# Moving the second writing of the empty rows from SyncE's queue to ScalarE's

### Which function is being tuned?

```python
x = h                                        # (8, 512, 128)
x = x + attn_a(layernorm(x), Wqvk, Wo)       # 16 heads of 8, causal
x = x + ffn(layernorm(x), gate_w, gate_b, w1, b1, w2, b2)
x = x + attn_b(layernorm(x), Wq, bq, Wdown, bdown, Wup, bup, Wout, bout)
x = x + ffn(layernorm(x), gate_w, gate_b, w1, b1, w2, b2)

def attn_b(x, ...):                          # heads attend to heads inside a token
    att = jnp.einsum('bthd,btgd->bthg', rope(q), rope(k)) / jnp.sqrt(8.0)
    att = jax.nn.softmax(att, axis=-1)
    out = jnp.einsum('bthg,btgd->bthd', att, v)
    return out.reshape(B, T, D) @ Wout + bout

def ffn(x, ...):                             # 24 experts, 2 for each token
    topk_val, topk_idx = lax.top_k(x @ gate_w + gate_b, 2)
    combine = jnp.sum(one_hot(topk_idx, 24) * softmax(topk_val)[..., None], axis=-2)
    h = gelu(jnp.einsum('bsd,edf->besf', x, w1) + b1)
    y = jnp.einsum('besf,efd->besd', h, w2) + b2
    return jnp.einsum('bse,besd->bsd', combine, y) + x
```

### What does the change do?

The second writing is taken out of SyncE's loop over the fetches. ScalarE issues it, one quarter at the end of its slot of tiles 0, 6, 12 and 18, behind a wait for the refilled `XI`. The same transfers are issued, with the same semaphores.

```diff
+EMPTY_AT = (0, 6, 12, 18)
...
-        def empty_rows(sp, ph, c):
+        def empty_rows(eng, ph, c):
...
-                sp.dma_start(places[e:e + 6, c * chunk:(c + 1) * chunk, :].rearrange("e (p a) w -> p e (a w)", p=P),
+                eng.dma_start(places[e:e + 6, c * chunk:(c + 1) * chunk, :].rearrange("e (p a) w -> p e (a w)", p=P),
                              XI[:, :, :].rearrange("p a w -> p (a w)").unsqueeze(1).broadcast_to([P, 6, STEP * ROW_W])
                              ).then_inc(f_empty[c], 16)
...
             for g in range(GROUPS):
                 fetch(sp, ph, g, 0)
                 if ph == 0:
                     fetch(sp, ph, g, 1)
-                    if 1 <= g <= GROUPS // 2:
-                        sp.wait_ge(f_refill, 2)
-                        empty_rows(sp, 1, g - 1)
...
+            def slot_end(T, s, g):
+                slot(T, s, g)
+                if T in EMPTY_AT:
+                    act.wait_ge(f_refill, 2)
+                    empty_rows(act, 1, EMPTY_AT.index(T))
+
             normalize(0, 0, 0)
-            over_eights(slot)
+            over_eights(slot_end)
```

More of the change, by code:

```diff
@@ L411, in empty_rows @@
             if c == GROUPS // 2 - 1:
-                sp.dma_start(places[:, TOKENS:REGION, :].rearrange("e p w -> p e w")[:, 0:NE],
+                eng.dma_start(places[:, TOKENS:REGION, :].rearrange("e p w -> p e w")[:, 0:NE],
                              XI[:, 0:1, :].broadcast_to([P, NE, ROW_W])).then_inc(f_empty[c], 16)
                 if ph == 0:
-                    sp.dma_start(rows_in[DUMMY:DUMMY + P, :], XI[:, 0, :]).then_inc(f_empty[c], 16)
+                    eng.dma_start(rows_in[DUMMY:DUMMY + P, :], XI[:, 0, :]).then_inc(f_empty[c], 16)
         def emptied(eng, ph, c):
```

### What did one profiled run look like?

The page is one execution under the profiler, slowest core; times in us unless marked ns, Lnnn a source line. Parts: engine busy times, 40 slices in busy tenths (PEclk is TensorE's granted clock), DMA queues, the critical chain, the costliest instruction groups (busy, mean ns, idle before and its releaser), DMA issues.

```text
span 1265.0 us, 28863 instructions
## 1 busy us (share of the span) xinstructions
PE 1006.5 (80%) x9560; PEld 786.2 (62%) x9560; DVE 745.7 (59%) x2060; ACT 700.4 (55%) x2110; POOL 757.4 (60%) x1122
## 2 busy tenths in 40 slices
PE   2798988888989872999995668888888734999991
PEld 0455554545545531999994356666666633999991
DVE  1477776777677842444443276678987742444444
ACT  1377866767667651555552445666666532555650
POOL 6754455656565235556564567679998653655661
PEclk9799999999899995999997678889988966999995
DMA  7999960000000002666665999950000003666667
GB/s 261 390 388 389 331 256 12 11 10 12 10 16 13 8 18 79 179 197 205 190 203 187 383 390 392 398 106 14 12 17 19 18 30 112 194 197 198 202 177 199
DMA packets 121849, 203.15 MB, mean 161 GB/s; under 512 B 13280, under 2 KB 67224, under 8 KB 121574
## 3 DMA queue, kind: packets, MB, share of 16 engines
q1 hardware_dynamic: 107750, 182.25, 43.7%
q0 software_dynamic: 9728, 16.95, 3.9%
q10 hardware_dynamic: 4224, 2.10, 0.6%
HBM read 76.72 MB, written 127.65 MB: 162 GB/s over the span
## 4 chain that ended last, share of the span: by engine, by line
PE 33%; POOL 24%; issue 18%; DVE 12%; SPq 5%; ACT 4%; DMA 3%; POOLq 1%; another core or an unknown queue 0%; ACTq 0%; DVEq 0%
POOL rows_out L781 13%; PE bank L983 7%; PE bank L1365 4%; PE bank L1326 4%; PE bank L1286 3%; SPq L408 3%; POOL SETTLE L780 3%; DMA PT<-rows_out 2%; PE bank L1307 2%; PE bank L1281 2%; POOL rows_in L637 2%; SPq L718 2%; DVE NMP L1521 2%; PE bank L1344 2%; PE bank L520 1%
## 5 line engine op out<-in xcount | busy, mean ns | idle before, releaser
L806 ACT ACTIVATE QT<-bank,B 128x128 f32<-128x128 f32 x704 | 201.1, 368 | 182.1 <-PE bank L829 104.8
L1464 ACT ACTIVATE PT<-bank 128x512 f32<-128x512 f32 x320 | 187.6, 602 | 76.0 <-PE bank L1307 73.4
L781 POOL DMA_INDIRECT rows_out<-Y,XI x176 | 174.7, 993 | 89.7 <-POOL SETTLE L780 82.0
L829 PE MATMUL bank<-XIT,PT 128*128 128x128 f32 x1408 | 192.5, 281 | 2.1 <-DVE XIT L882 1.7
L840 PE MATMUL bank<-W,QT 128*128 x1408 | 186.9, 276 | 1.3 <-ACT QT L806 1.3
L924 POOL TENSOR_TENSOR PT<-PT 128x512 f32<-128x512 f32 x128 | 157.2, 1261 | 34.7 <-ACT PT L1026 34.4
L829 PEld LDWEIGHTS bank<-XIT,PT 128*128 128x128 f32 x1408 | 174.2, 195 | 4.5 <-DVE XIT L882 2.5
L840 PEld LDWEIGHTS bank<-W,QT 128*128 128x128 f32 x1408 | 171.9, 193 | 1.6 <-issue 1.6
L637 POOL DMA_INDIRECT rows_in<-XG,POS x128 | 126.8, 991 | 49.8 <-issue 36.3
L1326 PE MATMUL bank<-KT,QT 48*128 48x384 bf16 (+3 forms) x512 | 122.8, 310 | 7.6 <-DVE NMP L1521 2.3
L1519 DVE TENSOR_REDUCE PX<-bank 128x4 f32<-128x512 f32 x128 | 88.2, 691 | 65.4 <-PE bank L1307 64.6
(11 more groups left out here) (195 smaller groups left out, 2059.7 us busy)
## 6 DMA issues: line engine op xcount, KB each, us to landing
rows_in<-XI SPq DMA_DIRECT2D x32, 3120.0 KB, 29.8
PT<-in_w_dram SPq DMA_DIRECT2D x176, 256.0 KB
XI<-rows_in SPq DMA_DIRECT2D x176, 65.0 KB
W<-in_w2pack_dram SPq DMA_DIRECT2D x4, 1536.0 KB, 14.8
PT<-rows_out SPq DMA_DIRECT2D x24, 256.0 KB, 6.4
rows_in<-XI SPq DMA_DIRECT2D x2, 1560.0 KB, 30.3
rows_out<-Y,XI POOLq DMA_INDIRECT x176
X<-in_h_dram SPq DMA_DIRECT2D x8, 256.0 KB, 5.1
```

Source lines behind the costliest of these rows:

```text
L781: pool.indirect_dma_start(out=rows_out, out_offset=bass.IndirectOffsetOnAxis(ap=XI_I[:, u, D + 1:D + 2], axis=0), in_=Y[:, u % 4, :], in_o ...
L806: a = act.activation(HT[:, u % 2, c, :], psH[u % 2][:, c * P:(c + 1) * P], ACT.Gelu, bias=B1[:, bass.ds(e * FC + c, 1)])
L829: mm = pe.matmul(psH[u % 2][:, c * P:(c + 1) * P], W1[:, u, c * P:(c + 1) * P], XIT[:, u % 2, :], start=True, stop=True)
L1464: act.activation(PT[:, m % PT_SLOTS, :], psB[m % 2][:, :], ACT.Exp, scale=float(D) ** -0.5).then_inc(exp_done, 1)
```

### What were the times without the change?

| what | value |
|---|---|
| time, median of 3 | 1273.44 us (1270.99 to 1274.96) |
| profiled execution: its time, its span | 1266.81 us, 1265.0 us |
| busy over the span: PE, DVE, ACT, POOL | 80%, 59%, 55%, 60% |
| DMA rate at 690 to 720, 720 to 750 us | 385, 403 GB/s |
| DMA rate at 840 to 870 us | 19 GB/s |
| chain of waits, 600 to 900 us: empty rows (L408), fetches (L718) on SyncE's queue | 12.1%, 7.5% |

### Did it help?

New time over old: 1.032, so slower.

| what | before | after |
|---|---|---|
| time, median | 1272.22 us (10 runs, 1268.51 to 1276.26) | 1312.94 us (9 runs, 1308.95 to 1317.24) |
| ratio to before, 95% interval | | 1.032 [1.0297, 1.0344] |
| span of the profiled execution | 1265.0 us | 1313.6 us |

The change made the kernel slower by 41 us. The two profiled executions lie 48.6 us apart, a little more than the medians; 42.5 us of that lie between the exponentials of tile 0 and those of tile 31 of the second attention (298.18 us before, 340.67 us after). Ratios here compare the means of fast runs without the profiled one, so those of the experiments differ a little from the quotients of the medians beside them.

What follows compares the result with a forecast made beforehand. ScalarE's in-order stream, with little room, was to set the loss: holds of 10 + 9 + 9 + 14 = 42 us, less 15 us gain and a few more made up, about +24 us, giving 1297 us, range 1260 to 1320.

Steps and rivals of the forecast that it cites:

- The gain: ScalarE's exponentials of tiles 2 and 6, second attention: waits of 13.23 and 2.21 us go as fetches land early, 15 us.
- The mechanism of the loss: ScalarE's in-order stream in the second attention: an issue waits for room in its queue, holding ScalarE as SyncE was held.
- The length of the holds: ScalarE issuing empty rows: held 15.0 us at tiles 0, 6 and 12, about 20 us at tile 18 with a fifth write.
- how much of a hold reaches the end: Second attention: others run on about one tile, so holds cost 8 to 10 us, the last 14, 42 us in all.
- lateness made up before the next: Second attention, tiles between holds: some lateness is recovered before the next hold, taking a few more us off the loss.
- The slack of 9.61 - 7.29 = 2.3 us a tile: ScalarE's rounds: 7.29 us where nothing else stops them, the next 9.61 us, so 2.3 us a tile makes up lateness.

### Why was the prediction right in its direction and too low in its size?

The main cause of the measured outcome: ScalarE's instruction stream stands still while it issues four large DMAs in a row, at the ends of tiles 0, 6, 12 and 18. The exponentials of the tiles behind wait 51.3 us for it, and all of that goes into the attention's time. With the same writes released at the same moments but issued by SyncE, behind the fetches that are needed early, the kernel took 1261.88 us, 0.982 of before, where the changed kernel took 1.032; between tile 0 and tile 31 that is 283.4 us instead of 340.7. The gain of the change, 14.8 us on the same count, takes only a part of these 57.3 us back, and tile 0 to 31 came out 42.5 us longer than before.

- **The gain came out at the predicted size, in part by luck.** The prediction took 15 us for ScalarE's waits at tiles 2 and 6, which it put down to GpSimd's waits on fetches that stood behind the empty rows in SyncE's queue. Those waits of GpSimd, 13.82 and 3.32 us before, are gone after the change. With the holds also gone (the writes issued by SyncE behind the early fetches), tile 0 to 31 took 283.38 us against 298.18 before: 14.8 us. But that is the balance of two other amounts. Up to tile 18 that kernel was 24.6 us ahead (153.4 us against 178.0), for the rounds right behind the two waits (a round runs from the exponentials of one tile to those of the next) became shorter as well: tile 2 to 3 took 10.08 us before and 7.30 there, tile 6 to 8 took 19.87 and 14.61. From tile 18 on it fell 9.8 us back.
- **The mechanism of the loss was right.** The prediction read off SyncE's issues (0.99, 0.55, 5.43, 8.05 us) that an issue waits for room in its queue, and that ScalarE would be held in the same way. It was: 0.38, 0.57, 4.34 and 8.96 us at tile 12. With one transfer a tile on the same queue of ScalarE, each issue took at most 0.42 us, and the kernel took 1258.42 us, 0.986 of before.
- **The length of the holds was somewhat too high.** The prediction had 15 us three times and 20 us at tile 18, 65 us in all; the issues took 14.5, 12.1, 14.3 and 14.2 us, 55 us in all, for the fifth, smaller transfer added only 1.48 us.
- **The step that failed was how much of a hold reaches the end.** The prediction let the others run on for about a tile, so that a hold would cost 8 to 10 us, the last one 14, 42 us in all, and took off more for lateness made up before the next. In place of 42 us less a few, the holds cost 340.67 - 283.38 = 57.3 us, more than the 51.3 us of waits themselves. Running on saved nothing: at tile 6 TensorE had work until 779 us, five microseconds into the hold, and then waited 11.58 us, nearly the whole 12.1 us of the hold, for one copy by ScalarE. That copy stands in ScalarE's stream behind the issues and the next exponentials, and ended at 790.5 us, 4.2 us behind the hold. Nothing was made up either: from the exponentials of tile 7 to those of tile 12 passed 48.1 us after the change and 46.0 with SyncE as the issuer, from tile 13 to 18 passed 52.3 and 47.9, from tile 19 to 24 passed 52.5 and 50.2. The slack of 9.61 - 7.29 = 2.3 us a tile was read from a single round, tile 5 to 6, and is the 2.21 us wait that the prediction had already counted as gain; after the change that round took 7.30 us.
- **What stays open** is the part beyond the waits, about 6 us. TensorE's granted clock is 0.50, its lower level of 1.2 GHz, behind the holds of tiles 6, 12 and 18, after 11.6 to 13.7 us without work. With 48 matmuls added to each hold it was higher, and the rounds behind the first three holds were 5.1 us shorter in sum (tile 13 to 14: 12.16 us at 0.86 instead of 15.09 at 0.50); but tile 0 to 31 still took 340.4 us, with holds 2.7 us longer and a slower round at tile 20. So the clock is a likely reason that the total does not show. The 9.8 us that the kernel with SyncE as the issuer lost from tile 18 on lie in rounds with a lower granted clock, too: tile 18 to 19 took 11.54 us at 0.56 against 9.77 at 0.83 before, tile 23 to 24 took 9.61 at 0.79 against 7.40 at 1.00. No run separates cause from effect there.

The Trainium skill, on the page "DMA: Bandwidth & Descriptors", in the section "Issuing engines are not separate DMA queues", says that DMAs of several issuing engines share the same 16 DMA engines, and that spreading the issue saves only the sequencer's time to initiate, "which is usually small relative to the DMA itself". This case agrees for a single transfer: 0.38 us of issue for 3120 KB, which drain in about 8 us. For four in a row it does not: the issues took 12.1 to 14.5 us, where 4 x 3.19 MB at 390 GB/s are an estimated 33 us of drain, so the issue was some 40% of it, and the measurement decides.

### What carries over to other kernels?

A DMA issue on a computing engine is an instruction in its stream: read from the trace how long a burst holds its issuer, and count that in full when the engine is a link of the chain that sets each round, even if it is busy only about half of the time. Put bursts on an engine with nothing else to do, behind the small transfers that somebody needs first, or spread them so that each finds its queue with room. Before counting on slack, look whether the others' idle times end on that very engine, and whether the longer round that shows the slack is not itself one of the waits.

### What did the runs show of the hardware?

The queues of SyncE and ScalarE both took two transfers of 3120 KB in 1 to 1.6 us and held the issuer at the third (5.43 and 4.34 us) and fourth (8.05 and 8.96 us); such a transfer drains in about 8 us at 390 GB/s. With 88 matmuls added on TensorE, which bridged the whole hold, the granted clock was 1.00 behind the holds of tiles 6, 12 and 18; without them it was 0.50, and with 48, which left 2 to 5 us of waiting, between 0.65 and 0.87.
